# Attention with a relative term: the way from scores to turned probabilities

## What was changed

- VectorE still adds window and scores and takes the row maximum, but writes the sum of the two window tiles back in place, and the other two tiles to a place that nobody reads.
- The maxima of eight heads are turned at once, split into three bf16 parts (ScalarE and VectorE by turns), written to DRAM and loaded as rows 96 to 98 of the query stacks; the key stacks have -1 in those rows.
- The two tiles outside the window are made again, turned and shifted by the maximum, by a product with keys and queries exchanged. The two window tiles are turned on TensorE, and a product with a matrix that has -1 in rows 96 to 98 alone subtracts the maximum in PSUM.
- ScalarE takes the exponential from PSUM straight into the turned probabilities; the copy is gone.
- A head is finished later: LAG_ST 16, LAG_EXP 17, LAG_PV 22, the jobs at the end of a unit some 5 to 14 slots later, TAIL 60 instead of 52.
- Rings: BRING 6, SRING 3, QRING 3. The empty edges of a window come by a second DMA from a blank row instead of a GpSimd memset; the third background of the skew is zeroed at the start.

The core of the diff:

```diff
-LAG_EXP, LAG_T, LAG_EV, LAG_PV = 2, 4, 5, 10
+LAG_ST, LAG_EXP, LAG_PV = 16, 17, 22
...
+            def write_maxima(m):
+                sp.wait_ge(a_max, 2 * (m + 1))
+                sp.wait_ge(v_max, 2 * (m + 1))
...
+                sp.dma_start(d_max[m % 2], maxT[:, :, :]).then_inc(s_mw, 16)
+
+            def load_maxima(m):
+                u, half = divmod(m, NH // HB)
+                sp.wait_ge(s_mw, 16 * (m + 1))
...
+                dst = q_st[SHIFT:SHIFT + 3, u // 2 % QRING, half * HB:(half + 1) * HB, u % 2 * P:(u % 2 + 1) * P]
+                sp.dma_start(dst, d_max[m % 2].rearrange("h a q -> a h q")).then_inc(s_ml, 16)
...
             def probs(n):
-                act.wait_ge(v_l, n + 1)
-                act.activation(lrow[:, n % LRING, :], lrow[:, n % LRING, :], ACT.Exp, bias=mins[:, n % 8:n % 8 + 1],
-                               scale=-1.0).then_inc(a_p, 1)
-
-            def copy_probs(n):
-                act.wait_ge(t_t, n + 1)
+                act.wait_ge(t_st, n + 1)
...
-                act.activation(pT[:, n % PRING, :, :].rearrange("p a b -> p (a b)"), p_t[n % 2][:, :], ACT.Copy)\
-                   .then_inc(a_t, 1)
+                act.activation(pT[:, n % PRING, :, :].rearrange("p a b -> p (a b)"), p_t[n % 2][:, :], ACT.Exp)\
+                   .then_inc(a_p, 1)
+
+            def maxima_first(m):
+
+                act.wait_ge(t_max, m + 1)
...
+                act.activation(maxT[:, 0, :], p_r[0:HB, 0:P], ACT.Copy).then_inc(a_max, 1)
...
-                dve.tensor_tensor_reduce(halves[0], halves[1], rel, -1.0, BIG, ALU.add, ALU.min,
-                                         mins[:, n % 8:n % 8 + 1]).then_inc(v_l, 1)
...
+                dve.tensor_tensor_reduce(two_blocks(JUNK_AT + n % 2 * WIN),
+                                         p_s[n % 2][:, :].rearrange("p (a c) -> p a c", c=WIN), two_blocks(ZERO_AT),
+                                         1.0, -BIG, ALU.add, ALU.max,
+                                         maxima[:, n // HB % 4, n % HB:n % HB + 1]).then_inc(v_l, 1)
+
+            def maxima_rest(m, i):
+
+                dve.wait_ge(a_max, 2 * m + i + 1)
+                dst = p_r[0:HB, P:2 * P] if i == 0 else maxT[:, 2, :]
+                dve.tensor_tensor(dst, p_r[0:HB, i * P:(i + 1) * P], maxT[:, i, :], ALU.subtract).then_inc(v_max, 1)
...
-            def turn_probs(n):
-                pe.wait_ge(a_p, n + 1)
+            def turn_maxima(m):
+
+                pe.wait_ge(v_l, HB * (m + 1))
+                pe.wait_ge(a_r, min(AHEAD + 2 * m + 3, GROUPS))
+                turn(p_r[0:HB, 0:P], maxima[:, m % 4, :]).then_inc(t_max, 1)
+
+            def shifted_scores(n):
...
+                if n % HB == 0:
+                    pe.wait_ge(s_ml, 16 * (n // HB + 1))
                 if n >= 2:
-                    pe.wait_ge(a_t, n - 1)
-                for t in range(QT):
-                    i = TILE_AT[n // NH % QT].index(t)
-                    last = turn(p_t[n % 2][:, t * P:(t + 1) * P], lrow[:, n % LRING, i * P:(i + 1) * P])
-                last.then_inc(t_t, 1)
+                    pe.wait_ge(a_p, n - 1)
+                source = key_columns(qt)
+                for i in (2, 3):
+                    pe.matmul(p_t[n % 2][:, i * P:(i + 1) * P], k_st[:, b % 2, h // 2, source[i]:source[i] + P],
+                              query_stack(n), start=True, stop=True)
+                for i in (0, 1):
+                    pe.matmul(p_t[n % 2][:, i * P:(i + 1) * P], win[:, g % BRING, j, i * P:(i + 1) * P], ident[:, :],
+                              start=(i == 0), stop=False, is_transpose=True)
+                pe.matmul(p_t[n % 2][:, 0:WIN], shift16[:, :], query_stack(n).unsqueeze(1).to_broadcast([SHIFT + 3, 2, P]),
+                          start=False, stop=True).then_inc(t_st, 1)
```

More of the change, by code:

```diff
@@ L57 @@
 WIN = 2 * P
+HB = 8
+SHIFT = 2 * ROWS
 AHEAD = 3
-LRING = 6
+QRING = 3
 PRING = 2 * NH
-BRING = 4
-SRING = 2
+BRING = 6
+SRING = 3
 DRING = 2
@@ L73 @@
 BIG = 3.0e38
-LAG_EXP, LAG_T, LAG_EV, LAG_PV = 2, 4, 5, 10
-UNIT_JOBS = {"xq": 7, "gate": 8, "up": 9, "ht": 22, "down": 33, "pvt": 28, "at": 43, "wo": 47}
-BATCH_JOBS = {"xn": 3, "q": 5, "v": 18, "k": 20}
-RELV_SLOTS = (22,) * 6 + (26,) * 6 + (30,) * 4
+LAG_ST, LAG_EXP, LAG_PV = 16, 17, 22
+UNIT_JOBS = {"xq": 7, "gate": 8, "up": 9, "ht": 22, "down": 33}
+BATCH_JOBS = {"xn": 3, "q": 5, "v": 27, "k": 29}
+LATE_JOBS = {"pvt": 42, "at": 50, "wo": 52}
+RELV_SLOTS = (34,) * 6 + (38,) * 6 + (42,) * 4
 RELV_STEPS = len(RELV_SLOTS)
@@ L85 @@
 W_SLOT = 0
-TAIL = 52
+TAIL = 60
 SLOTS = HEADS - NH + TAIL
+REL_AT = {g: g - 2 if g < AHEAD + 1 else GRP * (g - AHEAD) for g in range(2, GROUPS)}
+WINDOW_AT = {g: 5 if g == 2 else GRP * (g - 1) for g in range(2, GROUPS)}
+REL_IN = {n: g for g, n in REL_AT.items()}
+WINDOW_IN = {n: g for g, n in WINDOW_AT.items()}
 def due(n, offset):
@@ L109, in plan_jobs @@
         jobs += [(name, due_batch(n, at)) for name, at in BATCH_JOBS.items() if due_batch(n, at) is not None]
+        jobs += [(name, due(n, at)) for name, at in LATE_JOBS.items() if due(n, at) is not None]
     return {job: i for i, job in enumerate(jobs)}
@@ L161, in build @@
         steps = sb("steps", [P, GRP, P])
[L162 to L165, removed]
+        rel_space = sb("rel_space", [P, BRING * GRP * WIN + 3 * WIN])
+        ZERO_AT, JUNK_AT = BRING * GRP * WIN, (BRING * GRP + 1) * WIN
+        win = rel_space[:, 0:ZERO_AT].rearrange("p (b g c) -> p b g c", b=BRING, g=GRP)
+        zeros = rel_space[:, ZERO_AT:ZERO_AT + WIN]
+        maxima = sb("maxima", [P, 4, HB])
+        maxT = sb("maxT", [HB, 3, P], BF16)
         pT = sb("pT", [P, PRING, QT, P])
@@ L211, in build @@
         et_parts = spare[:, at:at + ROWS].bitcast(BF16).rearrange("r (e a d) -> r e a d", e=2, a=len(PAIRS))
-        ident16 = spare[:, at + ROWS:at + ROWS + P // 2].bitcast(BF16)
-        at = at + ROWS + P // 2
+        ones16 = spare[:, at + ROWS:at + ROWS + P // 2].bitcast(BF16)
+        ident16 = spare[:, at + ROWS + P // 2 + P:at + ROWS + P + P].bitcast(BF16)
+        vec_rows = spare[0:4, at + ROWS + P // 2:at + ROWS + P // 2 + P]
+        at = at + ROWS + P + P
         mv = spare[:, at:at + 2 * UNITS].rearrange("p (u s) -> p u s", s=2)
@@ L241, in build @@
         s_pk = [sem(f"k_parts_written{i}") for i in range(2)]
-        s_ql = [sem(f"q_stack_loaded{i}") for i in range(2)]
+        s_ql = [sem(f"q_stack_loaded{i}") for i in range(QRING)]
         s_kl = [sem(f"k_stack_loaded{i}") for i in range(2)]
@@ L245, in build @@
         s_br = [sem(f"window_loaded{i}") for i in range(BRING)]
+        s_one = sem("key_ones_loaded")
+        s_mw = sem("maxima_written")
+        s_ml = sem("maxima_loaded")
         s_xe = sem("x_end_loaded")
@@ L279, in build @@
         v_zero = sem("window_zeros_ready")
-        g_edge = sem("window_edges_zeroed")
         v_l = sem("score_rows_done")
+        g_one = sem("ones_ready")
+        t_max = sem("maxima_transposed")
+        a_max = sem("maxima_parts_cast")
+        v_max = sem("maxima_rests")
+        t_st = sem("shifted_scores_transposed_done")
         a_p = sem("probs_done")
-        t_t = sem("probs_transposed")
-        a_t = sem("probs_copied")
         t_pv = sem("pv_group_done")
@@ L318, in window_edge, with window_loads, query_stack, key_columns @@
             return {0: (0, 64), QT - 1: (192, WIN)}.get(qt)
-        def edges_before(g):
-            return sum(window_edge(i) is not None for i in range(g))
+        def window_loads(g):
+            return 16 * sum(1 if window_edge(i) is None else 2 for i in range(g % BRING, g + 1, BRING))
         def rel_needs(eng, n_group):
             hb = n_group * GRP // (2 * NH)
-            eng.wait_ge(s_ql[hb % 2], 16 * 6 * (hb // 2 + 1))
+            eng.wait_ge(s_ql[hb % QRING], 16 * 6 * (hb // QRING + 1))
+        def query_stack(n):
+            u, h = divmod(n, NH)
+            return q_st[:, u // 2 % QRING, h, u % 2 * P:(u % 2 + 1) * P]
+        def key_columns(qt):
+            return [t * P + (S if t < qt else 0) for t in TILE_AT[qt]]
         block = ctx.enter_context(nc.Block())
@@ L343, in _ @@
                 sp.dma_start(w_att[:, i, :], w).then_inc(s_w, 16)
-            sp.wait_ge(g_zeros, 1)
+            sp.wait_ge(v_zero, 1)
             def zero_background(i):
-                runs = GRP * WIN // P
-                dst = bass.AP(d_skew.tensor, d_skew.offset + i * GRP * P * WIN, [[runs * P, P], [P, runs], [1, P]])
-                sp.dma_start(dst, zeros[:, :].unsqueeze(1).to_broadcast([P, runs, P])).then_inc(s_z, 16)
+                dst = bass.AP(d_skew.tensor, d_skew.offset + i * GRP * P * WIN, [[GRP * WIN, P], [WIN, GRP], [1, WIN]])
+                sp.dma_start(dst, zeros.unsqueeze(1).to_broadcast([P, GRP, WIN])).then_inc(s_z, 16)
             for i in range(SRING):
@@ L359, in write_q_parts @@
                 if b >= 2:
-                    sp.wait_ge(s_ql[0], 16 * 6 * (b - 1))
-                    sp.wait_ge(s_ql[1], 16 * 6 * (b - 1))
```

(152 more changed lines are left out.)

77 lines of the change are left out of this document (41 added, 36 removed).

## The computation

```python
xn = layernorm(x)
q, k, v = (xn @ W.T + b, split into 16 heads of 8 channels)
idx = clip(key - query, -64, 64) + 64
logits = einsum('bhqd,bhkd->bhqk', q, k) + einsum('bhqd,qkd->bhqk', q, embK[idx])
w = softmax(logits, axis=-1)
out = einsum('bhqk,bhkd->bhqd', w, v) + einsum('bhqk,qkd->bhqd', w, embV[idx])
s = out @ Wo.T + bo
g = silu(fp4_feed_forward(xn))        # block-quantised gate, up and down products
return x + s * g
```

## Baseline

| | before |
|---|---|
| median of 3 runs | 496.19 us |
| the profiled execution, its span | 499.59 us, 496.7 us |
| PE busy, instructions | 401.9 us (81%), 6431 |
| DVE busy, instructions | 379.9 us (76%), 999 |
| ACT busy, instructions | 377.8 us (76%), 765 |
| POOL busy, instructions | 339.3 us (68%), 432 |
| packets of the DMA queues | 93197, 66.53 MB |

### Its profile

The page is one execution under the profiler, slowest core; times in us unless marked ns, Lnnn a source line. Parts: engine busy times, 40 slices in busy tenths (PEclk is TensorE's granted clock), DMA queues, the critical chain, the costliest instruction groups (busy, mean ns, idle before and its releaser), DMA issues.

```text
span 496.7 us, 16840 instructions
## 1 busy us (share of the span) xinstructions
PE 401.9 (81%) x6431; PEld 316.4 (64%) x6431; DVE 379.9 (76%) x999; ACT 377.8 (76%) x765; POOL 339.3 (68%) x432
## 2 busy tenths in 40 slices
PE   3413777998898996989799987988899999998884
PEld 1102555777677684777567775867767676777663
DVE  6798488797679697887679697976688787979742
ACT  2203897989789996889588987887698989888850
POOL 5464547568495968786766958786587868686454
PEclk9999999999899999999899999999799999999995
DMA  6586654367744453467743453668535353535200
GB/s 174 141 157 143 164 155 130 107 199 168 165 113 129 114 177 113 147 178 164 164 122 95 111 167 107 176 164 180 120 110 144 93 168 104 163 97 143 63 13 16
DMA packets 93197, 66.53 MB, mean 134 GB/s; under 512 B 4988, under 2 KB 92862, under 8 KB 93118
## 3 DMA queue, kind: packets, MB, share of 16 engines
q1 hardware_dynamic: 93118, 65.47, 49.9%
HBM read 42.25 MB, written 23.21 MB: 132 GB/s over the span
## 4 chain that ended last, share of the span: by engine, by line
PE 36%; ACT 21%; DMA 13%; issue 13%; POOL 8%; DVE 6%; SPq 3%; DVEq 0%; POOLq 0%; ACTq 0%
PE p_t L1111 10%; ACT pT L717 8%; PE p_pv L1213 8%; DMA d_skew<-d_rows 7%; ACT lrow L709 7%; PE p_rv L1236 4%; DMA win<-d_skew 4%; PE p_s L1185 4%; PE p_m L1275 2%; PE p_m L1288 2%; PE p_m L1111 2%; POOL d_rows L565 2%; DVE lrow L936 1%; ACT pv_sb L791 1%; PE p_m L1149 1%
## 5 line engine op out<-in xcount | busy, mean ns | idle before, releaser
L936 DVE CUSTOM_DVE_ANT_1 lrow<-p_s,win 128x512 f32<-128x512 f32 x240 | 161.2, 672 | 79.6 <-PE p_s L1185 72.3
L709 ACT ACTIVATE lrow<-lrow,mins 128x512 f32<-128x512 f32 x256 | 188.8, 738 | 2.2 <-DVE mins L936 2.2
L1111 PE MATMUL p_t<-ident,lrow 128*128 128x128 f32 x1024 | 159.5, 278 | 29.7 <-ACT pT L717 26.0
L717 ACT ACTIVATE pT<-p_t 128x512 f32<-128x512 f32 x256 | 156.0, 610 | 1.4 <-PE p_t L1111 1.4
L1111 PEld LDWEIGHTS p_t<-ident,lrow 128*128 128x128 f32 x1024 | 117.8, 142 | 57.8 <-issue 32.1
L1185 PE MATMUL p_s<-k_st,q_st 96*128 96x128 bf16 (+1 forms) x640 | 100.7, 256 | 9.2 <-DMA k_st<-d_parts 4.9
L565 POOL TENSOR_TENSOR d_rows<-d_rows,steps 128x512 f32<-128x512 f32 x64 | 82.1, 1283 | 5.0
L562 POOL TENSOR_TENSOR steps<-band,d_rows 128x512 f32<-128x512 f32 x64 | 69.2, 1081 | 11.5 <-ACT d_rows L725 11.4
L1213 PE MATMUL p_pv<-pT,vv 128*9 128x128 f32 x2048 | 69.8, 278 | 0.7 <-ACT pT L717 0.7
L1185 PEld LDWEIGHTS p_s<-k_st,q_st 96*128 96x128 bf16 x640 | 48.3, 98 | 25.3 <-issue 8.3
L1213 PEld LDWEIGHTS p_pv<-pT,vv 128*9 128x9 f32 x2048 | 50.3, 92 | 12.5 <-issue 10.9
(11 more groups left out here) (150 smaller groups left out, 664.9 us busy)
## 6 DMA issues: line engine op xcount, KB each, us to landing
d_skew<-d_rows SPq DMA_DIRECT2D x64, 256.0 KB, 3.3
win<-d_skew SPq DMA_DIRECT2D x32, 512.0 KB, 4.0
win<-d_skew SPq DMA_DIRECT2D x32, 384.0 KB, 3.5
d_parts<-qk_parts SPq DMA_DIRECT2D x12, 224.0 KB, 3.1
k_st<-d_parts SPq DMA_DIRECT2D x8, 336.0 KB
k_st<-d_parts SPq DMA_DIRECT2D x8, 224.0 KB
d_parts<-qk_parts SPq DMA_DIRECT2D x12, 128.0 KB, 3.9
q_st<-d_parts SPq DMA_DIRECT2D x16, 96.0 KB
```

What stands on the lines that cost most here:

```text
L709: act.activation(lrow[:, n % LRING, :], lrow[:, n % LRING, :], ACT.Exp, bias=mins[:, n % 8:n % 8 + 1], scale=-1.0).then_inc(a_p, 1)
L717: act.activation(pT[:, n % PRING, :, :].rearrange("p a b -> p (a b)"), p_t[n % 2][:, :], ACT.Copy)\
L936: dve.tensor_tensor_reduce(halves[0], halves[1], rel, -1.0, BIG, ALU.add, ALU.min, mins[:, n % 8:n % 8 + 1]).then_inc(v_l, 1)
L1111: return pe.transpose(dst, src, ident[0:rows, 0:rows])
```

## A guess before measuring

No engine was taken as full; ScalarE's PSUM copy most often stopped in-order TensorE. 496 us before, less 24 for that wait, plus 8 for the ends, gave 480 us, range 455 to 505 us.

## Measured

Run time went up by 25.2%.

The changed kernel took 622.94 us (median of 4 runs, 617.03 to 624.65) against 495.86 us before: a ratio of 1.2516, 95% interval 1.2461 to 1.2571. The profiled execution took 617.03 us, with a span of 615.1 us; the mean granted TensorE clock fell from 0.974 to 0.887.

A forecast was written before the change was run, and what follows sets the result against it.

The forecast's parts named there:

- TensorE's stream is about even: TensorE per head: dropping two float32 turns saves 0.23 us, the added bf16 products cost 0.22 us.
- The saving is the wait on ScalarE, about 24 us: Steady stretch, 120 to 460 us: one ScalarE pass per head goes, saving TensorE's 23.7 us in 63 waits for the PSUM copy.
- Heads are finished 16 slots behind ... I charge 8 us for the ends: Maxima pass through DRAM, so heads finish 16 slots behind, not two to five; longer drain and third background cost 8 us.
- The strongest way to the other side: Maxima's round trip, queued behind skew and window transfers, lands late; TensorE waits about 1 us at 32 blocks: 512 us.

## Afterwards

### Why the prediction was wrong

The forecast was 480 us, faster, in a range of 455 to 505 us; 622.94 us were measured. The prediction summed a saving on ScalarE of 24 us and 8 us for longer ends. The runs make a ladder from the old time, as measured beside them, to the new one (530.9 is a single run):

| step | us | adds |
|---|---|---|
| kernel before | 497 | |
| exchanged product, one ScalarE pass, old lags, no way of the maxima, edges by GpSimd | 489.6 | -7 |
| and the lag of 16 slots with its moved slots | 530.9 | +41 |
| and the way of the maxima | 550.6 | +20 |
| and the edge DMA: the changed kernel | 622.9 | +72 |

**The main cause was not in the sum at all.** The diff replaces a GpSimd memset of a window's empty edge by a DMA whose source has steps of zero, so that 512 packets read one stretch of 256 B in DRAM. It landed after a median of 10.2 us, where a window load of 512 KB took 4.2 us. It sits in the same queue as everything else: the skew writes took 5.1 us for 3.3, TensorE waited 43.2 us for maxima and VectorE 27.2 us for windows. With the memset back the kernel took 550.6 us; with the DMA kept but reading separate rows it took 553.2 us and the DMA landed in 4.3 us. The prediction gave this DMA no term, that is nothing; it costs 72 us, more than half of the loss.

**"TensorE's stream is about even."** Right: 0.46 us per head from start to start, before and after, at the higher clock level.

**"The saving is the wait on ScalarE, about 24 us."** Right in mechanism, but less was kept of it. Putting ScalarE's second pass back into the kernel of 530.9 us cost 23 to 25 us, and TensorE again waited for ScalarE, 18.4 us in 46 waits. But in the kernel with the old lags the stretch of 239 heads fell only by 16.2 us (400.5 to 384.3), and the start, up to the 17th maximum, took back 8.8 us: net 7 us. Of these 8.8 us, 5.4 lie ahead of the first maximum, and they were not TensorE's: its first score product began at 43.21 us, before at 44.01. VectorE came late to the first maximum (50.26 us for 44.91), because twelve operations of the layer normalisation ahead of it took 14.62 us instead of 9.14, beside GpSimd's work. GpSimd's zeroing of the third query stack, 3.51 us that the rings added, now falls there. What the start takes without that zeroing was not tried.

**"Heads are finished 16 slots behind ... I charge 8 us for the ends."** This is the term that failed among those that were in the sum. With the edges by GpSimd and without the way of the maxima the ends took 18.9 us more than before (8.1 at the start, 10.8 in the tail). The lag with its moved slots cost 41 us: 11.6 us in the tail, and 28.8 us in the steady stretch, where nothing was charged. A lag was treated as a matter of filling and draining. In a kernel whose engines each run one list in order it also moves work within each list: TensorE waited 34.4 us for VectorE's maxima (8.5 us with the old slots) and 19.8 us for GpSimd's quantised rows (6.8), VectorE 17.0 us for GpSimd's quantisation (0.7). These waits fell together with the time; which of them made it is argued, not shown.

**The strongest way to the other side**, the round trip of the maxima landing late at 1 us per block of eight heads, 32 us in all, was right in kind: the trace shows 43.2 us of such waits, though in 12 waits of up to 4.7 us. But they were the edge DMA's doing; with the edges zeroed by GpSimd they are gone. What the way of the maxima then cost was 20 us, and little of it is TensorE standing still. Of the 20.2 us of span between the kernels with and without that way, 16.3 are busy time of TensorE (417.0 us for 400.7). Its 32 turns of maxima make some 3 us of that by an estimate from the trace (0.10 us each from start to start); the mean granted clock was 0.928 for 0.945. ScalarE stood 70.6 us, in 32 waits, for VectorE's half of the split, but it has time to spare. What a split on one engine would give was not tried.

The chance of 0.30 for slower was too small, and the range too narrow for a diff that brings new DMAs, a new lag and new slots at once.

### What to carry to other kernels

Cost every new DMA by its access pattern, not by its bytes: many packets that read one small stretch of DRAM were 2.4 times as slow as the same packets from rows of their own, and the transfers beside them slowed too. A longer lag is a new schedule for every in-order engine, not only a fill and a drain; look at what now stands ahead of what in each list. The waits that other engines show for a relieved engine were a fair first price of the saving (24 us; 16 were kept in the steady stretch), but the new transfers and slots that come with the relief need prices too.

### What the runs showed of the hardware

- A DMA of 512 packets of 256 B landed after a median of 10.2 us when all packets read the same 256 B of DRAM, and after 4.3 us when they read 128 rows of 1 KB; number, size and destination were the same.
- VectorE's operations can take much longer beside GpSimd's. One normalisation of a 128x128 tile takes 0.33 us, and up to 5.95 us where operations of GpSimd run (the twelve before the first maximum, as minimum, median and maximum in ns, first in the kernel before, then in the one with the old lags; below them, from the second kernel, the start and duration of GpSimd's zeroing, during which the longest one ran):

```profile
L832 DVE TENSOR_SCALAR xn<-pT x12: 328/336/2528, 35.3 to 44.1; 128x128 f32<-128x128 f32 x12
L882 DVE TENSOR_SCALAR xn<-pT x12: 328/1184/5945, 35.5 to 48.7; 128x128 f32<-128x128 f32 x12
40.07 3.51 POOL L628 MEMSET q_st<- 99x4096 bf16 x1
```

- TensorE's clock made long waits dearer. In the kernel after, TensorE stood idle until 286.24 us, 4.00 us of it for the maxima; the windows show the granted clock fall and come back (columns: stretch, length, busy time of PE, PEld, DVE, ACT, POOL, PEclk, DMA share, GB/s):

```profile
283.00:286.00 3.00, 0.00 (x0) 0.00 (x0) 0.00 (x0) 0.00 (x0) 2.77 (x6) 0.91 0.35 93
286.00:292.00 6.00, 5.76 (x42) 4.53 (x46) 3.18 (x12) 2.06 (x6) 1.99 (x3) 0.50 1.02 191
292.00:297.00 5.00, 4.59 (x105) 3.84 (x98) 2.71 (x9) 2.97 (x7) 1.60 (x3) 0.97 0.49 112
```

From 286 to 292 us it ran at 0.50, the lower level of 1.2 GHz, after that idle stretch. From the start of a head's two turns to the start of the next product it then took 0.43 us, as here, instead of 0.22 at the higher level (251.69 to 251.91 us):

```profile
286.43 0.64 PE L1271 MATMUL p_t<-ident,rel_space 128*128 128x128 f32 x2
286.86 0.42 PE L1273 MATMUL p_t<-q_st,shift 99*128 99x256 bf16 x1
```

The mean granted clock fell with each step of the ladder: 0.968 with the old lags, 0.945 with the long one, 0.928 with the way of the maxima, 0.887 with the edge DMA.
